# Four layers of attention and feed-forward: the head joined with the first attention, the last attention's weights merged ahead

## What was changed

The head phase and its LayerNorm phase are gone as phases. The attention of layer 0 loads its own weights first, then x in 8 loads of 8 tiles (one ahead of the second context, seven behind it), and the three weights of the feed-forward in rounds 2, 6 and 10. VectorE takes the statistics of the first 8 tiles before the merge and of the other 56 before its loop; GpSimd works out mean and root. Each weight is scaled on VectorE (round 1, 9, 17), divided on GpSimd and rounded on VectorE (4, 12, 20), multiplied back on GpSimd (7, 15, 23), and turned in every second round from 8 on. The last attention takes the form of attention 0: Wk and Wq are merged into one matrix, Wv and Wo into another, and all its matmuls but the transposes use float16 parts. The two merges, in float32, and those of the biases stand on TensorE in the end of the ternary feed-forward, the keys' merge ahead of the last transposes, the rest ahead of the last down projection.

```diff
-def phase_start(k, q4):
...
+    EVERY, SCALED, DIVIDED, ROUNDED, MULTIPLIED, TURNED = 8, 1, 4, 4, 7, 8
...
         def turning(n):
 
-            return divmod(n - 2, GROUPS) if 2 <= n < 2 + 3 * GROUPS else None
+            i, at = divmod(n - TURNED, EVERY)
+            return (i, at // 2) if 0 <= i < 3 and at % 2 == 0 else None
+
+        def due(n, first):
+
+            i, at = divmod(n - first, EVERY)
+            return i if 0 <= i < 3 and at == 0 else None
...
+                def load_x(g):
+                    sp.dma_start(k.X[:, g * XG * D:(g + 1) * XG * D].rearrange("p (c d) -> p c d", d=D),
+                                 xd[:, g * XG:(g + 1) * XG, :]).then_inc(x_loaded[g], 16)
+
                 def store(b):
                     sp.dma_start(k.ctxpD[b], ctx_both[b % 2]).then_inc(ctx_stored[b % 2], 16)
 
                 for b in range(NB):
                     wait(sp, ctx_split, b - 1)
                     sp.dma_start(ctxT[b % 2][:, :], k.ctxT[b]).then_inc(ctx_loaded[b % 2], 16)
+                    if b == 0:
+                        load_x(0)
+                    if b == 1:
+                        for g in range(1, k.NC // XG):
+                            load_x(g)
                     if b >= 2:
                         store(b - 2)
+                    if b in (2, 6, 10):
+                        sp.dma_start(w4[b // 4], q4[b // 4]).then_inc(w4_loaded[b // 4], 16)
...
+                pe.wait_ge(consts, 4)
...
+                pe.wait_ge(wl_ready, 1)
+                keys(0)
+                keys_left(0)
+                turn_x(0)
+                turn_x(1)
+                pe.wait_ge(wl_ready, 2)
...
+                def norms(g):
+                    at = slice(g * XG, (g + 1) * XG)
+                    st = k.stats[:, :].rearrange("p (c s) -> p c s", s=6)[:, at]
+                    mean, rstd, sh = k.mean[:, at], k.rstd[:, at], shift[:, at]
+                    c = lambda value: fixed[value][:, :]
...
+                def w4_divide(i):
+                    pool.wait_ge(s4_step, 3 * (i + 1))
+                    pool.tensor_tensor(blocks(w4[i]), blocks(w4[i]), spread(inv4[i]), ALU.mult).then_inc(w4_divided, 1)
+
+                def w4_multiply(i):
+                    pool.wait_ge(w4_cut, i + 1)
+                    pool.tensor_tensor(blocks(w4[i]), blocks(w4[i]), spread(s4[i]), ALU.mult).then_inc(w4_ready, 1)
...
+                    if n == 0:
+                        norms(0)
+                        pool.wait_ge(b_scaled, 2)
+                    else:
+                        add_bias(n - 1)
+                    if n == 1:
+                        for g in range(1, k.NC // XG):
+                            norms(g)
+                    if due(n, DIVIDED) is not None:
+                        w4_divide(due(n, DIVIDED))
+                    if due(n, MULTIPLIED) is not None:
+                        w4_multiply(due(n, MULTIPLIED))
...
+                def input_statistics(n):
+                    for c in range(n * SC, (n + 1) * SC):
+                        dve.wait_ge(x_loaded[c // XG], 16)
+                        v.bn_stats(cols(k.stats, c * 6, 6), cols(k.X, c * D, D)).then_inc(in_stat, 1)
+
+                def w4_scales(i):
+                    dve.wait_ge(w4_loaded[i], 16)
+                    v.tensor_reduce(s4[i][:, :], blocks(w4[i]), AX.X, ALU.max, apply_absolute_value=True).then_inc(s4_step, 1)
+                    dve.wait_ge(s4_step, 3 * i + 1)
+                    v.tensor_scalar(s4[i][:, :], s4[i][:, :], 1.0 / 7.0, 1e-12, ALU.mult, ALU.max).then_inc(s4_step, 1)
+                    dve.wait_ge(s4_step, 3 * i + 2)
+                    v.reciprocal(inv4[i][:, :], s4[i][:, :]).then_inc(s4_step, 1)
+
+                def w4_round(i):
+                    dve.wait_ge(w4_divided, i + 1)
+                    v.tensor_copy(i4[i], w4[i]).then_inc(i4_ready, 1)
+                    dve.wait_ge(i4_ready, i + 1)
+                    v.tensor_scalar(w4[i], i4[i], -8.0, 7.0, ALU.max, ALU.min).then_inc(w4_cut, 1)
+
+                dve.wait_ge(consts, 4)
+                v.tensor_scalar(less, k.identb[:, :], -1.0, None, ALU.mult).then_inc(w_step, 1)
+                for n in range(XG // SC):
+                    input_statistics(n)
+                dve.wait_ge(merged, 1)
...
+                x_low(0)
+                for n in range(XG // SC, NB):
+                    input_statistics(n)
+                for n in range(NB + 1):
...
+                    if due(n, SCALED) is not None:
+                        w4_scales(due(n, SCALED))
+                    if due(n, ROUNDED) is not None:
+                        w4_round(due(n, ROUNDED))
...
+def phase_attention_with_output(k, name, gate, scale, moe_parts, merged_weights):
...
+        Wm, Wv, columns, bias = merged_weights
...
+                    if n < len(moe_raw):
+                        act.wait_ge(k.ahead_loaded["moe"], 16 * len(k.ahead["moe"]))
+                        a.activation(moe_parts[n][0][:, :], moe_raw[n][:, :], ACT.Copy, scale=M_SCALE).then_inc(moe_high, 1)
...
+                dve.wait_ge(w_loaded, NW)
+                by_row = Wm[:, :].rearrange("p (m d) -> p m d", d=D)
                 v.tensor_reduce(added[:, :], by_row, AX.X, ALU.add).then_inc(w_step, 1)
...
-def phase_attention_with_output(k, name, gate, scale, moe_parts):
...
-                def body(n, c):
-                    if n is not None:
-                        wait(pe, xln_ready, (n + 1) * SC)
-                        wait(pe, xT_ready, n)
-                        turn(ps_xT, xln).then_inc(x_turned, 1)
-                        wait(pe, ctx_split, n + 1)
-                        wait(pe, kT_ready, n * DH)
-                        project_parts(ps_k, Wkp, ctxp).then_inc(k_done, 1)
-                    if c is not None:
-                        wait(pe, p_ready, (c + 1) * SC)
-                        wait(pe, pT_ready, c)
-                        turn(ps_pT, p).then_inc(p_turned, 1)
-                    if n is not None:
-                        wait(pe, v_ready, n)
-                        natural_parts(ps_v, ctxp, Wvp).then_inc(v_done, 1)
-                        wait(pe, xT_ready, n + 1)
-                        wait(pe, qT_ready, n * DH)
-                        project_parts(ps_q, Wqp, xTp).then_inc(q_done, 1)
-                    if c is not None:
-                        wait(pe, pT_ready, c + 1)
-                        wait(pe, v_ready, c + 1)
-                        wait(pe, outT_ready, c)
-                        project(ps_o, v, pT).then_inc(attended, 1)
-                    if n is not None:
-                        wait(pe, kT_ready, (n + 1) * DH)
-                        wait(pe, qT_ready, (n + 1) * DH)
-                        wait(pe, p_ready, n * SC)
-                        natural(ps_s, qT, kT).then_inc(scored, 1)
-                    if c is not None:
-                        wait(pe, outT_ready, c + 1)
-                        wait(pe, x_added, c * SC)
-                        natural(ps_y, outT, Wo).then_inc(summed, 1)
-                skewed(pe, k.NB, body)
-
-            @block.scalar
-            def _(act):
...
+                def merge(out, w, x):
+                    for m in range(DH):
+                        for h in range(DH):
+                            mm = mm_(out[:, m * D:(m + 1) * D], w[:, h * D + m * P:h * D + (m + 1) * P], x[:, h * D:(h + 1) * D],
+                                     start=h == 0, stop=h == DH - 1)
+                    return mm
+
+                def merge_keys():
+                    pe.wait_ge(k.ahead_loaded["att3"], 16 * len(k.ahead["att3"]))
+                    pe.wait_ge(sil_ready, 2 * k.NC)
+                    merge(ps_g, WkT, WqT).then_inc(keys_merged, 1)
+
+                def merge_values():
+                    pe.wait_ge(h_ready, 2 * k.NC)
+                    merge(ps_u, Wv, Wo)
+                    pe.wait_ge(xT_ready, k.NC)
+                    for at, (w, b) in enumerate(((WkT, Bq), (WqT, Bk))):
+                        for m in range(DH):
+                            for h in range(DH):
+                                mm_(ps_b[:, at * DH + m:at * DH + m + 1], w[:, h * D + m * P:h * D + (m + 1) * P], b[:, h:h + 1],
+                                    start=h == 0, stop=h == DH - 1)
+                    pe.wait_ge(bv_ready, DH)
+                    for h in range(DH):
+                        mm = mm_(ps_b[:, D:2 * D], bvs[:, h * P:(h + 1) * P], Wo[:, h * D:(h + 1) * D], start=h == 0, stop=h == DH - 1)
+                    mm.then_inc(values_merged, 1)
...
+                        if p == k.NC - 1:
+                            merge_keys()
...
                 skewed3(pe, k.NC, body)
+                merge_values()
                 down(k.NC - 1, 1)
...
+                keys, values, columns, bias = merged
+                act.wait_ge(keys_merged, 1)
+                s_.activation(keys[:, :], ps_g[:, 0:DH * D], ACT.Copy).then_inc(taken, 1)
+                act.wait_ge(values_merged, 1)
```

(53 more changed lines are left out.)

533 lines of the change are left out of this document (303 added, 230 removed).

## What the kernel has to compute

```python
def _L0_xattn_ref(event_f, img_f, Wq, bq, Wk, bk, Wv, bv):
    q, k, v = event_f @ Wq + bq, img_f @ Wk + bk, img_f @ Wv + bv
    return softmax(q @ k.T / sqrt(256)) @ v            # one head, 256 wide
# weights of the first feed-forward, in blocks of 32:
#   s = max(max|wb| / 7, 1e-12);  clip(round(wb / s), -8, 7) * s
# third feed-forward: ternary weights, activations rounded to 8 bits per row
def _L3_xattn_ref(q, k, v, Wq, bq, Wk, bk, Wv, bv, Wo, bo):
    qp, kp, vp = q @ Wq.T + bq, k @ Wk.T + bk, v @ Wv.T + bv
    out = softmax(qp @ kp.T * 0.25) @ vp               # one head here too
    return out @ Wo.T + bo
x = x + tanh(g_xattn[0]) * _L0_xattn_ref(_layernorm(x), ctx, ...)
x = x + tanh(g_ffn[0])   * _L0_ffn_ref(_layernorm(x), ...)      # 4-bit weights
... layers 1 and 2 ...
x = x + tanh(g_xattn[3]) * _L3_xattn_ref(_layernorm(x), ctx, ctx, ...)
x = x + tanh(g_ffn[3])   * _L3_ffn_ref(_layernorm(x), ...)      # experts
```

## Baseline

| | |
|---|---|
| time, median of 3 runs | 1751.62 us (1743.26 to 1753.25) |
| the profiled execution | 1742.43 us |
| its span on the slowest core | 1740.7 us |
| TensorE busy in the span | 1402.0 us (81%) |
| VectorE, ScalarE, GpSimd busy | 1279.8, 925.0, 383.0 us |
| 0 to 52.8 us (head, LayerNorm): TensorE, VectorE busy | 0.0, 39.7 us |
| 52.8 to 73.8 us (prologue of attention 0): TensorE, VectorE busy | 12.1, 4.7 us |
| 1555 to 1569 us (end of the ternary feed-forward): TensorE busy | 5.8 us |

### Profiler output for the unedited kernel

How to read it: one execution, slowest core, us unless ns; L and a number is a source line. 1 busy time by engine, 2 the same in 40 slices (tenths; PEclk the granted TensorE clock), 3 DMA queues, 4 the chain that set the end, 5 groups by cost and what they waited for, 6 DMA issues and landing times. The chain is left out here.

```text
span 1740.7 us, 26473 instructions; the slowest of 8 cores (1726.3 to 1740.7 us)
## 1 busy us (share of the span) xinstructions
PE 1402.0 (81%) x9486; PEld 943.8 (54%) x9486; DVE 1279.8 (74%) x2332; ACT 925.0 (53%) x1485; POOL 383.0 (22%) x429
## 2 busy tenths in 40 slices
PE   0598997899899689969968299985865899667698
PEld 0477886455443244458855178872333687436455
DVE  7477888699799979967778378886956855385553
ACT  0477785677477768877716244434543332165121
POOL 4254553000000000023240168771003001002000
PEclk9999999899999899989989699997977897598699
DMA  8221221343345455688958377756000000000000
GB/s 247 70 74 62 75 85 49 121 170 121 133 157 182 167 176 180 200 283 295 303 177 266 116 195 201 193 146 198 35 1 25 14 14 1 0 1 25 1 1 24
DMA packets 106945, 208.26 MB, mean 120 GB/s; under 512 B 14016, under 2 KB 51904, under 8 KB 105792
## 3 DMA queue, kind: packets, MB, share of 16 engines
q1 hardware_dynamic: 106816, 206.58, 37.4%
HBM read 133.07 MB, written 73.40 MB: 119 GB/s over the span
## 5 line engine op out<-in xcount | busy, mean ns | idle before, releaser
L1018 PE MATMUL q4c_ps_u<-X,wuT_high 128*128 128x512 f16 x384 | 115.4, 382 | 18.1 <-PEq L72 18.1
L1018 PE MATMUL q4b_ps_u<-X,wuT_high 128*128 128x512 f16 x384 | 115.5, 383 | 8.4 <-PEq L72 4.7
L1018 PE MATMUL q4a_ps_g<-X,wgT_high 128*128 128x512 f16 x384 | 115.6, 383 | 1.2 <-ACT X L1112 1.2
L2288 DVE TENSOR_REDUCE hmax<-q8a_ps_h 128x2 f32<-128x1024 f32 x64 | 75.2, 1219 | 5.5 <-PE q8a_ps_h L2202 5.2
L1561 PE MATMUL q4d_ps_d<-wdT_high,uq 128*128 128x256 f16 x384 | 66.3, 278 | 16.0 <-DVE uq L1506 16.0
L2012 ACT ACTIVATE mlstm_E<-mlstm_ps_a 128x512 f32<-128x512 f32 x96 | 57.2, 596 | 37.1 <-PE mlstm_ps_a L1950 21.4
L1018 PE MATMUL q4a_ps_g<-X,wgT_low 128*128 128x512 f16 x192 | 73.4, 382 | 0.0
L1018 PE MATMUL q4c_ps_u<-X,wuT_low 128*128 128x512 f16 x192 | 73.3, 382 | 0.0
L1018 PE MATMUL q4b_ps_u<-X,wuT_low 128*128 128x512 f16 x192 | 73.3, 382 | 0.0
L2079 DVE TENSOR_TENSOR mlstm_C<-mlstm_ps_qk,mlstm_E 128x512 f32<-128x512 f32 x96 | 65.4, 682 | 10.1 <-PE mlstm_ps_qk L1971 8.5
L1018 PEld LDWEIGHTS q4c_ps_u<-X,wuT_high 128*128 128x128 f16 x384 | 37.7, 98 | 64.4 <-issue 19.7
(11 more groups left out here) (630 smaller groups left out, 4320.8 us busy)
## 6 DMA issues: line engine op xcount, KB each, us to landing
units<-q4a_gate SPq DMA_DIRECT2D x24, 512.0 KB, 2.6
q4b_gate<-units SPq DMA_DIRECT2D x24, 512.0 KB, 4.3
units<-q4b_gate SPq DMA_DIRECT2D x24, 512.0 KB, 4.9
q4c_prod<-units SPq DMA_DIRECT2D x24, 512.0 KB, 4.4
units<-q4c_prod SPq DMA_DIRECT2D x24, 512.0 KB, 5.2
q4d_o<-units SPq DMA_DIRECT2D x24, 512.0 KB, 7.3
values<-q4d_vp SPq DMA_DIRECT2D x32, 260.0 KB, 4.7
mlstm_va<-values SPq DMA_DIRECT2D x32, 260.0 KB, 3.6
```

What stands on the lines that cost most here:

```text
L1018: mm = nc.tensor.matmul(out[:, b * TB:(b + 1) * TB], weights[:, h * H0 + j * P:h * H0 + (j + 1) * P], xp[:, (part * DH + h) * TB:(part * D ...
L2288: v.tensor_reduce(k.hmax[:, :].rearrange("p (f n) -> p f n", f=FC)[:, j:j + PAIR, c], ps_h[:, at:at + PAIR * TB].rearrange("p (f t) -> p f ...
```

## On the chip

The edit saved 0.83% of the run time.

The changed kernel takes 1737.92 us against 1752.95 before (medians of 12 runs each). The ratio is 0.9917 with a 95% interval of 0.989 to 0.9944: 0.8% faster, 14.5 us of 1752.95. The two profiled executions took 1742.43 and 1732.24 us.

A forecast was written before the change was run, and what follows sets the result against it. Bounds: a serial head prologue, attention 0's loop with TensorE and VectorE nearly full, and the last attention's slow float32 matmuls. Head and loop 21 plus tail 8 made 29 us less, 1751.6 to 1722 us, range 1706 to 1740.

The forecast's parts named there:

- 21 in the first attention: Head and attention 0: about 32 us less from the earlier loop start, 11 us given back by quantising, 21 us remain.
- 8 in the tail: Ternary feed-forward and last attention: 18 us less in the attention, some 10 us merge delay, net 8 us less.
- The loop starts near 43 us instead of 76, 32 us less: Head: weight load, merge and splits start at once; after 19 us of input statistics VectorE's loop starts about 32 us earlier.
- The quantising in the loop gives back 11 us of it: Attention 0 loop: scales and rounding, three times each, beside more GpSimd work, give back 11 us of the earlier start.
- the slack of a round: Attention 0 loop: about 1 us of slack a round, into which the quantising goes.
- The slower outcome that I had named: Each quantising step stalls the loop 5 us, x's load delays context, merge outweighs savings: about 1757 us; over 1% slower, 0.05.
- priced the rounding at 1.9 to 4.4 us: Attention 0 loop: each of three rounding steps takes 1.9 to 4.4 us, beside scales of 3.1 us each.
- the load, which I had feared: Attention 0, part of the slower case of about 1757 us: the load of x holds back the context queued behind it.
- The last attention falls by 18 us: Last attention: slow float32 matmuls and query projection go; rounds fall to some 8 us, expert splits inside; 18 us less.
- The merge delays the down projection by 10 us: End of ternary feed-forward: 16 matmuls at 0.47 us, 16 thin ones and bias delay the half-clock down projection some 10 us.

The follow-up runs named there:

- the tail alone: Kernel before with only the new ternary feed-forward (two merges at its end), the new last attention and their weight layout: 1749.96 us against 1754.82, ratio 0.9951.

## Afterwards

### Why the prediction was wrong

The forecast was 1722 us, 29 us less; 14.5 less were measured. The direction and the range (1706 to 1740, measured 1737.9) held, but the outcome that I held most likely, more than 1% faster at a chance of 0.78, did not come: the time moved by 0.8%. That the range held is in part luck: the stages that the change touches gave 5.9 us in the traces, where I had added up 21 in the first attention and 8 in the tail.

**The main cause of the outcome.** Attention 0 starts its loop 29.6 us earlier and ends only 1.5 us earlier, because what had filled the empty prologue now stands in a loop whose VectorE was busy 82% of the time before: the quantising of the feed-forward's weights, and the mean and root of the input tiles. With the quantising left out of the loop the attention of layer 0 ended 22.4 us earlier and the kernel took 1721.8 us, against 1737.9 with the whole change. With the mean and root of the input tiles worked out on GpSimd one group in every fourth round, and not seven in one, it ended 11.2 us earlier and the kernel took 1727.0 us. Nearly all that is left of the gain in the traces is in the tail: 9.9 us less in the last attention, 5.5 more in the ternary feed-forward; with that half of the change alone the ratio was 0.9951 (0.9903 to 0.9999).

**"The loop starts near 43 us instead of 76, 32 us less": right.** It starts at 47 us, 29.6 us less (76 less 43, which I wrote as 32, is 33). The statistics of 56 tiles took 18.4 us, as the rate of the 16 tiles at 0.33 us said.

**"The quantising in the loop gives back 11 us of it": this step failed.** The loop gave back 28. Two errors and one gift are in it.

First, I put the slack of a round (about 1 us of VectorE) against the six steps as if it could be used wherever a step stands. A step in one place delays the value's low part and the maximum behind it by its whole length, and TensorE and ScalarE wait; rounds of 6.4 to 6.7 us became 9.5, and often the next one was long too. 19.5 us of VectorE's time cost 22.4 us, 3.7 us for each of the six steps. The slower outcome that I had named, 5 us a step, was nearer than my estimate. Nor is all of that time work: the two rounding operations took 3.5 us beside GpSimd operations on 128x512 tiles, and 1.9 us with the mean and root spread over the rounds, where smaller GpSimd operations stood beside them. I had priced the rounding at 1.9 to 4.4 us, so it is not the length of the steps that failed but that a slack would take them up.

Second, I saw that GpSimd got the mean and root and did not add them up: 12 small operations, one of them a power, take 4.3 us for each group, seven groups 30 us, and the context of the third sequence is split only behind them. The second round took 16.5 to 18.2 us for that and not 6.7; with the groups spread it took 7.5, with the load of x as it was, so the load, which I had feared, held nothing back there.

The gift: a weight's blocks are now turned (transposed on TensorE) in every second round. Before, a turning round took 7.8 to 8.0 us where a plain one took 6.4, with 12 of them on end; now a pair of rounds, one of them turning, takes 13.6 us where two plain ones take 12.7. I had not counted it. With the blocks turned on end in the changed kernel, TensorE waited ahead of nine of them for VectorE's eviction of the block before, 16.6 us in all, and the attention ended 13.7 us later. From the rounds of the run without quantising, whose last 29 rounds stand 10.5 us above plain ones where those of the kernel before stood 17.7 us above, it is some 7 us.

The terms, in the mean of the cores: -30.0 for the start, +22.4 for the quantising, +12.3 for the first two rounds, -7.1 for the turning, +0.5 behind the last round, together -1.9; the traces show -1.5. They are differences of the same traces, so that they add up shows that no part is left out, not that each cause is right.

The small VectorE operations got slower as well. The scaling of the maxima (128x2) takes 0.17 us alone; its median over the loop went from 0.24 to 0.60 us. In rounds where it takes 0.6 or 0.7 us it begins beside GpSimd's addition of the bias, 0.7 us a piece, and ends with the first piece. The Trainium skill, "SBUF — State Buffer", section "Who interferes with whom", says that a `tensor_scalar` in a mode with two ports takes the port pair that it shares with GpSimd, and that whoever comes second is blocked until the other's instruction ends. The trace agrees in that the same instruction takes from 0.17 to 0.73 us, the long ones beside a GpSimd operation of 0.7 us. What it costs is not settled. Without the quantising the plain rounds at the start took 6.36 us with 0.24 us for this operation, and all rounds from the first turned block on 6.6 to 7.0 us with 0.6 to 0.7; but with ScalarE's eviction of the turned block put back to where it stood before, the operation took 0.24 and 0.31 us in the late rounds, and a pair of rounds 13.9 us and not 13.6.

**"The last attention falls by 18 us": right in kind, too large.** It fell by 9.9 us. I took 8 us a round with the splits of the expert weights inside; a round without a large split took 7.2 us, those with one 13.8 and 11.3. ScalarE's half (3.6 us) and VectorE's (4.6) of the largest weight stand one behind the other. With VectorE's half a round later the stage fell by 3.3 us. The two long rounds stand 10.7 us above the short one, more than the miss of 8.1 us; how the other 5 us divide between the halves and the clock, which was 0.50 from 1602.7 to 1609.5 us, inside them, was not taken apart.

**"The merge delays the down projection by 10 us": right in kind, too large.** The ternary feed-forward grew by 5.5 us. I took 0.47 us a matmul from the head's merge for all 16, and left the down projection at half clock. The keys' merge, 8 matmuls at a granted clock of 0.50, took 3.62 us, and during it TensorE was busy the whole time; from then on the clock was 1.00, the values' merge took 1.95 us for 8 and the down projection 1.04 where it had been 1.89 at 0.50. That is 2.8 us of the miss of 4.5. By my estimate another 0.9 us of the keys' merge was hidden: VectorE was still at the last rounding, and the last transposes began 2.7 us behind it and not 3.6. The Trainium skill, "TensorE: Matmul & The Clock Gate", section "What's actually happening", says that an idle TensorE falls to 1.2 GHz and activity lifts it to 2.4; the trace agrees here, with 0.50 from 1562.2 us on in the kernel before, after 6.2 us in which TensorE was busy 2.39 us, and 1.00 from 1561.8 us on in the changed one, after 6.0 us in which it was busy 5.94. It does not agree everywhere: the last section has a core that stayed at 0.50 with TensorE busy.

**What stays open.** The time fell by 14.5 us and the profiled executions by 10.2; the stages that the change touches explain 5.9 in the mean of the cores. The interval of the ratio (4.7 us to either side) covers about half of the gap of 8.6 us. Over the executions that the ratios use, the mean of the eight cores fell by 9.0 us (1736.0 over 11 of the kernel before, 1727.0 over 9 of the changed one) and the slowest core by 13.4 (1748.5 to 1735.1). So some 4 us lie in single slow cores: 13 of 88 cores took over 1745 us before, and none of 72 after. Whether the change has to do with that is not shown: the executions stand at different times, and single slow cores appear in variants of the changed kernel too (one of eight each with the turned blocks' eviction put back and with VectorE's half of a split later).

### What to carry to other kernels

Work moved from an idle prologue into a pipelined loop is not made free by a mean slack: here VectorE was idle 18% of the loop, and six pieces of about 3.3 us still cost their whole length, since there was no gap of that size at their place in the round. Cut such work into pieces of the size of the gap, or leave it where the engine waits anyway, and add up what goes to a helper engine as for the busy one: 84 tiny GpSimd operations in one round cost 10 us here. Look also at what the helper does at the same moment: a rounding step took 3.5 us beside one kind of GpSimd work and 1.9 beside another. A block that is turned through one buffer in every second round was cheaper than one in every round, since the wait for the buffer was gone by the next.

### What the runs showed of the hardware

A GpSimd power on 128x8 values took 1.64 us, where add, subtract and multiply on the same tile took 0.20 us.

VectorE's conversion of 128x1536 values from float32 to int8 and its clipping back to float32 took 0.95 and 0.96 us, but 1.70 and 1.79 us beside GpSimd operations on 128x512 tiles, one of which took 1.75 us and not 1.15. In the head of the kernel before, the clipping took 3.41 us once, beside a GpSimd product on 128x1536 of 3.42 us that took 2.78 the next time.

The grouped-query attention of layer 2, the same code in all kernels, took about 170 us on most cores and 186.2 us on single ones (one of 8 in the profile of the kernel before, two with the tail alone, one each with the turned blocks' eviction put back and with VectorE's half of a split later, none in the changed kernel). Its end on core 6 of the kernel before; the columns are the window, its length, busy us and number of instructions of TensorE's matmuls, its weight loads, VectorE, ScalarE and GpSimd, the mean granted clock, and share and GB/s of the DMA:

```profile
1440.00:1480.00 40.00, 38.93 (x234) 30.78 (x232) 21.71 (x42) 12.54 (x21) 4.91 (x6) 0.76 0.01 1
1480.00:1512.80 32.80, 22.41 (x98) 18.19 (x98) 11.07 (x22) 3.66 (x7) 2.12 (x3) 0.50 0.00 0
...
1463.30:1495.00 31.70, 30.76 (x124) 24.42 (x125) 14.49 (x23) 7.76 (x13) 2.83 (x3) 0.50 0.00 1
```

and on core 0 of the same run:

```profile
1439.00:1479.00 40.00, 38.93 (x294) 32.01 (x291) 25.63 (x48) 15.17 (x26) 4.92 (x6) 0.96 0.01 1
1479.00:1495.40 16.40, 6.01 (x36) 4.47 (x35) 7.17 (x16) 0.92 (x3) 2.12 (x3) 0.69 0.00 0
```

In the first window TensorE was busy 38.93 of 40 us on both cores, but core 6 did 234 matmuls where core 0 did 294. From 1463.3 us to the end of the stage core 6 was at 1.2 GHz (a granted clock of 0.50), although TensorE was busy 30.76 of the first 31.7 us. The stage took 16 us longer, more than the whole measured gain. Such a core was the slowest of the eight in each of the four profiles that have one; the next other core stood 4.9 to 21.6 us below it. Why it meets one core and not its neighbour was not tried.
